# A graph layer's output stage: a row laid into PSUM by ScalarE, three banks for each half, a block's sum in its own round, row-wise operations on GpSimd

### Which function is being tuned?

```python
xn = _layernorm(x, axis=-1)                       # x: 6250 rows of 256
x = x + _L0_gnn_ref(xn, ...) + _L0_mix_ref(xn[None], ...)[0]
x = x + _L0_ffn_ref(_layernorm(x, axis=-1)[None], ...)[0]

def _L0_gnn_ref(h, Wq, Wk, Wv, Wo, gamma, beta, edge_src, edge_dst):   # edge_dst sorted, 100000 edges
    ...                                           # softmax of the scores over the edges of each row
    attn_out = agg / (denom[:, :, None] + 1e-09)
    y = attn_out.reshape(N, HEADS * DV) @ Wo + h
    return (y - mu) * rsqrt(var + LN_EPS) * gamma + beta

def _L0_mix_ref(x, Wqkv, Wout, gamma):            # linear attention
    ...                                           # context = softmax(k)^T v, out = softmax(q) context
    return _layernorm_gamma(out @ Wout, gamma)

def _L0_ffn_ref(x, attention_mask, wr, br, w1, b1, w2, b2):
    weights = x @ wr + br                         # the upper half of the rows by weight, less one
    ...                                           # gelu(sel @ w1 + b1) @ w2 + b2, times the weight, into its row
    return processed + x
```

### Which lines change?

ScalarE copies the row `NI` into its bank of `PG` (`lay`) in place of the product by the identity; three products with zeros open the banks once. The halves lie in banks of their own, three for each (`PG`, `PM`), and the transposes have two (`PT`). `second` and `base` move to GpSimd. VectorE's `first` comes at the end of the block's own round. The first four blocks of rows are loaded at the end of the edge phase. Semaphores that outlive a phase are cleared with the last phase's.

```diff
@@ -41,6 +41,7 @@
 TABS = 3
 DW = D + 1
 DIGIT = 16
+OUT_ROWS = 17000
 X2_EARLY = 40
 AWAY = 1e6
 
@@ -956,6 +957,13 @@
             load_key(0)
             load_value(0)
             turns(sp, turn)
+            rows = Carver(m.arena, OUT_ROWS)
+            first = [rows(4 * D).rearrange("p (u c) -> p u c", u=4) for _ in range(3)]
+            assert (TURNS - 1) % 3 == 0 and OUT_ROWS >= GROUP * KVW and rows.at <= SLOTS * KVW
+            sp.wait_ge(stepped, (TURNS - 1) * GROUP)
+            for b in range(4):
+                for ring, source, signal in zip(first, (m.qs_d, m.xn_d, m.xb_d), (m.q_in, m.n_in, m.xb_in)):
+                    sp.dma_start(ring[:, b, :], source[b * P:(b + 1) * P, :]).then_inc(signal[b], 16)
 
         @block.gpsimd
         def _(pool):
@@ -1431,6 +1439,7 @@
     X2 = m.arena[:, 0:NB * DW].rearrange("p (b c) -> p b c", c=DW)
     take = Carver(m.arena, 17000)
     ring = lambda k, n: take(k * n).rearrange("p (u c) -> p u c", u=k)
+    assert take.at == OUT_ROWS
     QI, NI, XB, BASE = (ring(4, D) for _ in range(4))
     AI, YG, YX = (ring(3, D) for _ in range(3))
     ATQ = ring(3, 2 * D)
@@ -1438,21 +1447,24 @@
     RD = take(NB * HEADS)
     VAR, SD, BST = ring(6, 4), ring(6, 4), ring(2, 6)
     LINE = ring(4, 2)
+    BLANK = take(D // 2, BF16)
     AHEAD = 3
...
         sem = lambda n: m.sem(n)
         four = lambda n: [m.sem(f"{n}{u}") for u in range(4)]
-        PT = ctx.enter_context(nc.psum_tensor("POT", [P, 3, 512], F32))
-        PO = ctx.enter_context(nc.psum_tensor("POO", [P, 4, 512], F32))
-        q_in, n_in, xb_in, base_out = four("o_qin"), four("o_nin"), four("o_xbin"), m.base_out
+        PT = ctx.enter_context(nc.psum_tensor("POT", [P, 2, 512], F32))
+        PG = ctx.enter_context(nc.psum_tensor("POG", [P, 3, 512], F32))[:, :, 0:D]
+        PM = ctx.enter_context(nc.psum_tensor("POM", [P, 3, 512], F32))[:, :, 0:D]
+        q_in, n_in, xb_in, base_out = m.q_in, m.n_in, m.xb_in, m.base_out
         shares, at_made, turned, at_copied, o_made = (sem(n) for n in (
...
         x2_made, base_made, weighed = (sem(n) for n in ("o_x2", "o_base", "o_weighed"))
         lined, tabled, begun = sem("o_lined"), sem("o_tabled"), sem("o_begun")
+        laid, opened, blanked = sem("o_laid"), sem("o_opened"), sem("o_blanked")
         chain = sem("o_chain")
         block = ctx.enter_context(nc.Block())
         X1 = lambda b: m.QA[:, b * AW + AW:b * AW + AW + D]
@@ -1462,7 +1474,7 @@
             def load(b):
                 need(sp, turned, b - 3)
                 sp.dma_start(QI[:, b % 4, :], m.qs_d[b * P:(b + 1) * P, :]).then_inc(q_in[b % 4], 16)
-                need(sp, o_made, b - 3)
+                need(sp, laid, b - 3)
                 sp.dma_start(NI[:, b % 4, :], m.xn_d[b * P:(b + 1) * P, :]).then_inc(n_in[b % 4], 16)
 
             def load_x(b):
@@ -1476,9 +1488,9 @@
                 sp.wait_ge(base_made, b + 1)
                 sp.dma_start(a.out[b * P:b * P + n, :], BASE[0:n, b % 4, :]).then_inc(base_out[b % 4], 16)
             for s in range(NB + 11):
-                if s < NB:
+                if 4 <= s < NB:
                     load(s)
-                if 0 <= s - 2 < NB:
+                if 4 <= s - 2 < NB:
                     load_x(s - 2)
                 if 0 <= s - 10 < NB:
                     store(s - 10)
@@ -1499,7 +1511,19 @@
                 need(pool, x1_made, b - 2)
                 nc.gpsimd.tensor_tensor(YX[:, b % 3, :], YG[:, b % 3, :], XB[:, b % 4, :], ALU.add).then_inc(summed, 1)
 
-            for s in range(NB + 3):
+            def base(b):
+                pool.wait_ge(lined, 2 * b + 2)
+                if b >= 4:
+                    pool.wait_ge(base_out[b % 4], b // 4 * 16)
+                nc.gpsimd.tensor_scalar(BASE[:, b % 4, :], X1(b), LINE[:, b % 4, 1:2], LINE[:, b % 4, 0:1],
+                                        ALU.mult, ALU.add).then_inc(base_made, 1)
+
+            def second(b):
+                pool.wait_ge(lined, 2 * b + 1)
+                nc.gpsimd.tensor_scalar(X2[:, b, 0:D], X1(b), SD[:, (b + AHEAD) % 6, 1:2], LINE[:, b % 4, 0:1],
+                                        ALU.mult, ALU.add).then_inc(x2_made, 1)
+
+            for s in range(NB + 7):
                 if s == 0:
                     pool.wait_ge(shares, 1)
                 if s == EARLY:
@@ -1508,6 +1532,9 @@
                     attended(s)
                 if 0 <= s - 3 < NB:
                     add_x(s - 3)
+                if 0 <= s - 6 < NB:
+                    second(s - 6)
+                    base(s - 6)
             for r in range(4):
                 nc.gpsimd.tensor_scalar(f.hits[:, r, :], m.iota_row[:, 1:DIGIT], float(DIGIT ** (3 - r)), None, ALU.mult)
                 nc.gpsimd.memset(f.steps[:, r, :], float(DIGIT ** (3 - r)))
@@ -1523,14 +1550,14 @@
             def copy(b):
                 act.wait_ge(turned, b + 1)
                 need(act, o_made, b - 2)
-                nc.scalar.activation(ATQ[:, b % 3, :], PT[:, b % 3, :], ACT.Copy).then_inc(at_copied, 1)
+                nc.scalar.activation(ATQ[:, b % 3, :], PT[:, b % 2, :], ACT.Copy).then_inc(at_copied, 1)
 
             def squares(b):
                 act.wait_ge(o_made, b + 1)
                 need(act, inverted, b - 5)
-                for k in range(2):
+                for k, half in enumerate((PG[:, b % 3, :], PM[:, b % 3, :])):
                     need(act, squared, b * 2 + k)
-                    nc.scalar.activation(SQUARE, PO[:, b % 4, k * D:(k + 1) * D], ACT.Square, scale=1.0 / 16,
+                    nc.scalar.activation(SQUARE, half, ACT.Square, scale=1.0 / 16,
                                          accum_out=VAR[:, b % 6, 2 + k:3 + k]).then_inc(squared, 1)
 
             def roots(t):
@@ -1541,54 +1568,51 @@
                 need(act, inverted, t - 5)
                 nc.scalar.activation(SD[:, t % 6, lo:hi], VAR[:, t % 6, lo:hi], ACT.Sqrt, bias=m.eps[:, :]).then_inc(rooted, 1)
 
-            def second(b):
-                act.wait_ge(lined, 2 * b + 1)
-                nc.scalar.activation(X2[:, b, 0:D], X1(b), ACT.Identity, scale=SD[:, (b + AHEAD) % 6, 1:2],
-                                     bias=LINE[:, b % 4, 0:1]).then_inc(x2_made, 1)
-
-            def base(b):
-                act.wait_ge(lined, 2 * b + 2)
-                if b >= 4:
-                    act.wait_ge(base_out[b % 4], b // 4 * 16)
-                nc.scalar.activation(BASE[:, b % 4, :], X1(b), ACT.Identity, scale=LINE[:, b % 4, 1:2],
-                                     bias=LINE[:, b % 4, 0:1]).then_inc(base_made, 1)
+            def lay(b):
+                act.wait_ge(n_in[b % 4], (b // 4 + 1) * 16)
+                need(act, scaled, 2 * (b - 3) + 1)
+                need(act, squared, 2 * (b - 3) + 2)
+                nc.scalar.activation(PG[:, b % 3, :], NI[:, b % 4, :], ACT.Copy).then_inc(laid, 1)
             nc.scalar.activation(SQUARE[:, 0:1], m.ones[:, 0:1], ACT.Sqrt, bias=m.eps[:, :]).then_inc(begun, 1)
             act.wait_ge(begun, 1)
-            for s in range(NB + 2 * AHEAD):
+            act.wait_ge(opened, 1)
+            for s in range(NB + AHEAD + 2):
                 if s < NB:
                     copy(s)
+                    lay(s)
                 if 0 <= s - 2 < NB:
                     squares(s - 2)
                 if 2 <= s < NB + AHEAD + 2:
                     roots(s - 2)
-                if 0 <= s - 2 * AHEAD < NB:
-                    second(s - 2 * AHEAD)
-                    base(s - 2 * AHEAD)
 
...
             def turn(b):
                 pe.wait_ge(q_in[b % 4], (b // 4 + 1) * 16)
-                need(pe, at_copied, b - 2)
+                need(pe, at_copied, b - 1)
                 for k in range(2):
-                    nc.tensor.transpose(PT[:, b % 3, D + k * P:D + (k + 1) * P], QI[:, b % 4, k * P:(k + 1) * P], m.ident[:, :])
+                    nc.tensor.transpose(PT[:, b % 2, D + k * P:D + (k + 1) * P], QI[:, b % 4, k * P:(k + 1) * P], m.ident[:, :])
                 pe.wait_ge(at_made, b + 1)
                 for k in range(2):
-                    ins = nc.tensor.transpose(PT[:, b % 3, k * P:(k + 1) * P], AI[:, b % 3, k * P:(k + 1) * P], m.ident[:, :])
+                    ins = nc.tensor.transpose(PT[:, b % 2, k * P:(k + 1) * P], AI[:, b % 3, k * P:(k + 1) * P], m.ident[:, :])
                 ins.then_inc(turned, 1)
 
             def mix(b):
-                need(pe, x1_made, b - 3)
-                need(pe, squared, 2 * (b - 3))
-                pe.wait_ge(n_in[b % 4], (b // 4 + 1) * 16)
-                nc.tensor.matmul(PO[:, b % 4, 0:D], m.ident[:, :], NI[:, b % 4, :], start=True, stop=False)
                 pe.wait_ge(at_copied, b + 1)
+                pe.wait_ge(laid, b + 1)
                 for k in range(2):
-                    nc.tensor.matmul(PO[:, b % 4, 0:D], ATQ[:, b % 3, k * P:(k + 1) * P], m.Wo[:, k, :], start=False, stop=(k == 1))
```

(37 more changed lines are left out.)

### Where does the old version spend its time?

The page is one execution under the profiler, slowest core; times in us unless marked ns, Lnnn a source line. Parts: engine busy times, 40 slices in busy tenths (PEclk is TensorE's granted clock), DMA queues, the critical chain, the costliest instruction groups (busy, mean ns, idle before and its releaser), DMA issues. The chain is left out here.

```text
span 1880.2 us, 34917 instructions
## 1 busy us (share of the span) xinstructions
PE 1680.2 (89%) x6917; PEld 1058.4 (56%) x6918; DVE 1373.1 (73%) x2648; ACT 1088.6 (58%) x2759; POOL 1007.3 (54%) x1104
## 2 busy tenths in 40 slices
PE   6999996899999999999999999999999899729997
PEld 3444443555555555555555555555556588626765
DVE  5756535988888888888888888888888679961111
ACT  3344443566666666666666666666666589912121
POOL 4111125767666667666666766666666044414432
PEclk9999998999999999999999999999999999959999
DMA  7565567787777777888887777877777069722111
GB/s 231 190 209 184 181 218 252 230 241 236 230 231 229 231 234 232 233 233 233 237 233 236 232 231 229 232 232 234 231 234 210 19 191 246 216 77 62 54 48 33
DMA packets 215275, 374.91 MB, mean 199 GB/s; under 512 B 33761, under 2 KB 139466, under 8 KB 215162
## 3 DMA queue, kind: packets, MB, share of 16 engines
q0 software_dynamic: 70592, 232.25, 42.2%
q1 hardware_dynamic: 140522, 139.01, 24.1%
q10 hardware_dynamic: 4080, 2.76, 0.5%
HBM read 311.06 MB, written 63.65 MB: 199 GB/s over the span
## 5 line engine op out<-in xcount | busy, mean ns | idle before, releaser
L968 POOL DMA_INDIRECT arena<-kv_rows,source x816 | 798.0, 978 | 360.7 <-issue 217.8
L1111 PE MATMUL PACC<-arena 128*128 (+1 forms) x1664 | 577.0, 428 | 7.8 <-DVE PACC L1329 0.8
L1097 PE MATMUL PQ<-block_rows,arena 128*128 x1664 | 510.7, 397 | 56.4 <-DVE arena L1255 49.2
L1018 ACT ACTIVATE block_rows<-PACC x832 | 319.8, 384 | 362.8 <-PE PACC L1117 304.9
L1097 PEld LDWEIGHTS PQ<-block_rows,arena 128*128 128x128 f32 x1664 | 300.6, 192 | 111.6 <-issue 69.4
L1111 PEld LDWEIGHTS PACC<-arena 128*128 128x128 f32 x1664 | 253.5, 189 | 52.3 <-issue 42.0
L1269 DVE TENSOR_TENSOR arena<-arena,PSM 128x1056 f32<-128x1056 f32 x208 | 259.2, 1247 | 28.7 <-PE PSM L1175 28.7
L1255 DVE TENSOR_TENSOR arena<-PQ,arena 128x1024 f32<-128x1024 f32 x208 | 254.0, 1221 | 23.1 <-DVE w_project L1309 14.8
L521 PE MATMUL PP<-w_project,arena 128*128 128x512 f32 x588 | 264.2, 599 | 0.1
L1261 DVE TENSOR_REDUCE w_project<-arena 128x32 f32<-128x1024 f32 x208 | 252.0, 1212 | 0.0
L1117 PEld LDWEIGHTS PACC<-arena 1*128 1x128 bf16 x832 | 75.3, 90 | 281.5 <-issue 281.5
(11 more groups left out here) (269 smaller groups left out, 1983.5 us busy)
## 6 DMA issues: line engine op xcount, KB each, us to landing
arena<-rel_rows SPq DMA_DIRECT2D x104, 256.0 KB, 4.8
arena<-kv_rows,source POOLq DMA_INDIRECT x832, 3.8
kv_rows<-arena SPq DMA_DIRECT2D x49, 260.0 KB, 2.0
w_project<-chunk_tables SPq DMA_DIRECT2D x52, 132.0 KB
xn_rows<-arena SPq DMA_DIRECT2D x49, 128.5 KB, 3.9
xn_rows<-arena SPq DMA_DIRECT2D x49, 128.0 KB, 1.9
mix_v_rows<-arena SPq DMA_DIRECT2D x49, 128.0 KB, 2.0
mix_k_rows<-arena SPq DMA_DIRECT2D x49, 128.0 KB, 2.0
```

The lines of the kernel that those rows point to most:

```text
L968: nc.gpsimd.indirect_dma_start(out=RING[:, u * GROUP + j, :], out_offset=None, in_=m.kv_d[:, :], in_offset=bass.IndirectOffsetOnAxis(ap=m. ...
L1018: nc.scalar.activation(m.QA[:, ds(w // 4, AW)], PA[:, ds(bank(w % 4), AW)], ACT.Copy).then_inc(shut, 1)
L1097: ins = nc.tensor.matmul(PQ[:, q % 2, j * D:(j + 1) * D], OHT[:, q // 2, 4 * (q % 2) + j, :], m.QA[:, ds(start, D)], start=True, stop=True)
L1111: nc.tensor.matmul(PA[:, ds(bank(v % 4), AW)], OH[:, q // 2, 4 * (q % 2) + j, :], m.arena[:, ds(place + (4 * q + j) * KVW + D, AW)], start ...
```

### How fast was the old version?

| | |
|---|---|
| three runs, us | 1873.39, 1874.2, 1877.23 |
| profiled execution: time, span, us | 1881.9, 1880.2 |
| mean granted clock of TensorE, share of full | 0.976 |
| output stage, 1600 to 1620 us: busy us of 20, PE / DVE / ACT / POOL | 20.00 / 18.38 / 19.48 / 10.00 |
| ScalarE, mean ns: `copy` / one of `squares` / `second` / `base` | 579 / 376 / 587 / 586 |
| TensorE: the two passes of the identity's product, start to the next product's start, us | 0.43 |

### Faster or slower?

Slower: a run takes 1.2% more time than it did.

The changed kernel took 1897.53 us (median of four, 1894.52 to 1900.46) against 1875.72 us before (four runs); the ratio is 1.0117, its 95% interval 1.0096 to 1.0138. The profiled execution took 1897.35 us, its span is 1895.6 us.

What follows compares the result with a forecast made beforehand. A new loop through ScalarE's copy was to set the output stage's round at 2.52 us: 0.14 us by 48 rounds, 6.7 us, with the ends about 9 us together, giving 1866 us, between 1857 and 1882.

Steps and rivals of the forecast that it cites:

- ScalarE relieved of the two row-wise operations, TensorE rid of the product by the identity: Output stage: ScalarE would need about 2.1 us a round and TensorE 2.2, and both would wait.
- A new loop through ScalarE's copy of the row into PSUM: Output stage: copy awaits the scaling three blocks earlier, then squares, root, reciprocal, next scaling; 2.52 us a round, gaining 6.7 us.
- GpSimd's round of 2.35 us: Output stage: GpSimd's 0.73 and 0.62 us plus two moved operations at 0.5 us each make 2.35 us, hidden.
- The strongest way to a slower kernel: GpSimd's two new operations cost 0.75 us each, its round is 2.85 us, the time about 1881 us; slower overall 0.22.
- The ends: Rows ready at stage start, about 1 us; last sum a round earlier, 1 us; one semaphore clearing gone, under 1 us.

### Why was the prediction wrong?

It forecast 1866 us, between 1857 and 1882, a gain of about 9 us; measured were 1897.53 us against 1875.72.

- **ScalarE relieved of the two row-wise operations, TensorE rid of the product by the identity: right, and worth nothing.** They then wait about 1.0 and 0.7 us in each round of 3.1 us. (TensorE, which the prediction called nearly as busy as ScalarE before, was the busier of the two, 20.00 us of 20 against 19.48.)
- **A new loop through ScalarE's copy of the row into PSUM, 2.52 us a round: right as a loop, but its gain did not come.** In the changed kernel a longer loop hid it. With GpSimd's two operations behind its next division, and VectorE's weighing of a row reading one row instead of two, it set most rounds at 2.56 us; with a few longer ones the mean was 2.61, against 2.66 before, and the time 1877.41 us against 1877.97, no gain beyond the noise.
- **The step that failed: GpSimd's round of 2.35 us, with the two operations moved to it, "is hidden".** I added up GpSimd's durations and compared the sum with the round. The sum was not far off: with the collisions told below it is 2.55 us, and GpSimd waits 0.55 us of each round of 3.1. But the two operations were put between the addition, which waits for a block's scaling, and the division for a block four later, without which TensorE cannot transpose, ScalarE cannot go on in its own order to the squares and the root of a block two later, and VectorE cannot scale that one. The chain is 6.21 us for two rounds, 3.105 each, and no engine is full. This chain is the main cause of the measured outcome: with nothing but the two operations put behind the division, the same work took 1880.87 us against 1877.97, a ratio of 1.0013 in place of 1.0117, and rounds of 2.72 us in place of 3.04. The kernel before with only these two operations moved to GpSimd, ahead of the division, lost as much as the whole change (1898.41 us, ratio 1.0112).
- **A second cost that the prediction left out: collisions on SBUF.** VectorE's weighing went from 0.42 to 0.74 us, and one of GpSimd's two operations took 0.72 us where its twin took 0.56: the weighing reads two rows of SBUF while GpSimd reads. With a weighing that reads one row (the row's greatest element in place of its weighted sum) they took 0.41 and 0.56, and the change cost 1.0072 instead of 1.0117. This cost adds to the loop, and with the two operations behind the division it sets VectorE's round at 2.73 us.
- **The strongest way to a slower kernel: the right engine, the wrong mechanism.** It had GpSimd full, at 2.85 us a round with 0.75 us for each of the two operations, and 1881 us; measured were 0.72 and 0.56, and GpSimd was not full. Its evidence, 0.50 us for a single column, was itself such a collision: that operation ran beside a weighing (from 1642.81 and 1642.79), and it took 0.24 us in the changed kernel's trace, where VectorE was idle.
- **The ends.** From the last copy of the phase ahead to the first scaling, where the early load of rows should gain 1 us, it took 1.8 us less. The end of the stage became 1.0 us longer, not 1 us shorter: GpSimd's last rows and then its tables for the next phase come behind each other. From there to the end, where one clearing of semaphores was saved, it took 0.3 us less. So 18.2 us lost in the rounds met about 1 us of gains.

### What carries over to other kernels?

When work is moved to an idle engine, its place in that engine's order counts, and not only the engine's load: follow the chain from what the operation ahead waits for to what the operation behind releases, all the way round, and divide by the rounds it spans. If every engine waits a little in each round and none is full, look for such a chain in the waits; here it closed over four engines, and a change of order without a change of work gave back nine tenths of the loss. Work that nobody waits for belongs behind the work that somebody does.

### What did the runs show of the hardware?

VectorE's operations with two inputs in SBUF and GpSimd's operations held each other up here. VectorE's weighing of 256 columns took 0.41 us alone and 0.78 beside GpSimd's addition; GpSimd's division took 0.61 alone and 0.80 beside the weighing; VectorE's operation on one column, 0.16 us alone, took 0.62 when it started in the same hundredth as GpSimd's division of 0.61 us, and ended with it. The one that started first kept nearly its time: the addition took 0.73 us with the weighing beside it and without, and a weighing that began 0.01 us ahead of a GpSimd operation took 0.46. A reduction that reads one row took 0.41 us under the same addition, and VectorE's first scaling, which reads one row from PSUM and one from SBUF, took 0.47 with one of GpSimd's row-wise operations beside it and without.

The Trainium skill, SBUF — State Buffer, section "Who interferes with whom", says that a VectorE instruction with two SBUF inputs contends with a GpSimd instruction that reads SBUF, and one with a single SBUF input, outside the two-port modes, does not. These traces agree, with the numbers above.
